# Relu attention with 32-row and 32-column matmul groups, turned outputs, and the experts' rows summed by GpSimd

## The diff under test

The relu attention is written anew, and unrolled over the eight chunks; the tail of a chunk is spread over the next two. The features of a pair of heads use 32 rows of TensorE, four pairs in four row groups; the context and its key sums are formed turned, 32 output columns a pair, in four column groups, then turned once a sequence by a transpose; numerators and denominators come out with the heads on the partitions and 512 tokens along the row, and are divided in that shape into `attn_ta` and `attn_tb`. The parts of the projections that have 64 rows are paired in two row groups. PSUM's ring has six banks. From the third chunk on GpSimd, instead of VectorE, rounds, scales and adds the experts' rows. In the second layer `close_attention` takes the turned rows as they are, without copies or transposes, and is unrolled. The core of the diff (the lines taken out of the relu attention stand in the listing above; its projection of v, the reading of the context by VectorE and the turning transposes are left out here):

```diff
--- before.py
+++ after.py
-def pipeline(eng, turns, start, step, finish):
+def pipeline(eng, turns, start, step, finish, unrolled=False):
     start()
+    if unrolled:
+        chunks = [(u, k) for k in range(turns) for u in range(2)]
+        for n, this in enumerate(chunks):
+            step(this, chunks[n - 1] if n else None, chunks[n + 1] if n + 1 < len(chunks) else None)
+        finish()
+        return
...
+        TURNED = layer == 1
+        if not TURNED:
+            rows = sb("rows", [P, 2, CT, D])
+            rows_ta = sb("rows_ta", [P, 2, CHUNK])
+            rows_tb = sb("rows_tb", [DB + 1, 2, CHUNK])
...
+                if TURNED:
+                    first = (2 * k + u) * CHUNK
+                    rows_a, rows_b = s.attn_ta[:, first:first + CHUNK], s.attn_tb[:, first:first + CHUNK]
+                else:
+                    pe.wait_ge(two["rows_act"][u], START + 2 * (k + 1))
+                    rows_a, rows_b = rows_ta[:, u, :], rows_tb[:, u, :]
...
+                        nc.tensor.matmul(dst, rows_a[:, toks], wo_a[:], start=True, stop=False)
+                        last = nc.tensor.matmul(dst, rows_b[:, toks], wo_b[:], start=False, stop=True)
...
-                if nxt:
+                if nxt and not TURNED:
                     transpose_rows(*nxt)
...
+        HEADS = 2
+        PAIRS = H // HEADS
+        PA = 4
+        R = 32
+        CHUNKS = NT // CT
+        SLOTS = 6
+        PS_X, PS_C = 6, 7
+        LOW, HIGH = slice(0, DB), slice(DB, P)
...
+            def close_experts(c):
+                u = c % 2
+                for j in range(CT):
+                    pool.wait_ge(landed[u][j], 16 * (c // 2 + 1))
+                chunk = slice(c * CT, (c + 1) * CT)
+                nc.gpsimd.tensor_copy(rounded[:], rows[:, u]).then_inc(mixing, 1)
+                pool.wait_ge(mixing, START + 2 * (c - 2) + 1)
+                nc.gpsimd.tensor_tensor(rows[:, u], rounded[:], s.gate[:, 0, chunk].unsqueeze(2).to_broadcast([P, CT, D]),
+                                        ALU.mult).then_inc(mixing, 1)
+                pool.wait_ge(mixing, START + 2 * (c - 2) + 2)
+                nc.gpsimd.tensor_tensor(h[:, chunk, :], h[:, chunk, :], rows[:, u], ALU.add).then_inc(mixed, 1)
+            gather(0)
+            gather(1)
...
+            def features(unit, dst):
+                dve.wait_ge(*full(unit))
+                nc.vector.tensor_scalar(dst, ps[:, bank(unit), :], 0.0, KERNEL_EPS, ALU.max, ALU.add
+                                        ).then_inc(ring_free[bank(unit)], 1)
...
+            def divide(c):
+                num_a, both_b, den_a = (("out", c, i) for i in range(3))
+                cols = slice(c * CHUNK, (c + 1) * CHUNK)
+                if c:
+                    dve.wait_ge(*left(("out", c - 1, 0)))
+                    dve.wait_ge(*left(("out", c - 1, 1)))
+                dve.wait_ge(*full(den_a))
+                nc.vector.reciprocal(inv_a[:], ps[:, bank(den_a), :]).then_inc(ring_free[bank(den_a)], 1)
+                dve.wait_ge(*full(both_b))
+                link(nc.vector.reciprocal(inv_b[:], ps[HIGH, bank(both_b), :]))
+                dve.wait_ge(*full(num_a))
+                dve.wait_ge(*left(den_a))
+                nc.vector.tensor_tensor(s.attn_ta[:, cols], ps[:, bank(num_a), :], inv_a[:], ALU.mult
+                                        ).then_inc(ring_free[bank(num_a)], 1)
+                nc.vector.tensor_tensor(s.attn_tb[0:DB, cols], ps[LOW, bank(both_b), :], inv_b[:], ALU.mult
+                                        ).then_inc(ring_free[bank(both_b)], 1)
+            prepare(0)
+            prepare(1)
+            for c in range(CHUNKS):
+                    features(("kf", c, p), k_feat[:, c % 2, p, :])
+                if c and c % 2 == 0:
+                    read_context(c // 2 - 1)
+                if c + 2 < CHUNKS:
+                    prepare(c + 2)
+                if c >= 2:
+                    divide(c - 2)
+                for p in range(PAIRS):
+                    features(("qf", c, p), q_feat[:, p, c % 2, :])
+            read_context(B - 1)
+            divide(CHUNKS - 2)
+            divide(CHUNKS - 1)
...
+            def project_qk(c):
+                units = [("qk", c, r) for r in range(3)]
+                pe.wait_ge(xt_done, START + 2 * (c + 1))
+                claim(units)
+                dst = [ps[:, bank(unit), :] for unit in units]
+                x = [xt[:, c % 2, w, :] for w in range(2)]
+                nc.tensor.matmul(dst[0], w_full[:, 0, :], x[0], start=True, stop=False)
+                nc.tensor.matmul(dst[1], w_full[:, 1, :], x[1], start=True, stop=False)
+                nc.tensor.matmul(dst[0], w_half[HIGH, 0, :], xt[HIGH, c % 2, 1, :], start=False, stop=True
+                                 ).then_inc(ring_full[bank(units[0])], 1)
+                nc.tensor.matmul(dst[1], w_half[LOW, 1, :], xt[LOW, c % 2, 0, :], start=False, stop=True
+                                 ).then_inc(ring_full[bank(units[1])], 1)
+                nc.tensor.matmul(dst[2], w_half[HIGH, 2, :], xt[HIGH, c % 2, 1, :], start=True, stop=False)
+                nc.tensor.matmul(dst[2], w_full[:, 2, :], x[0], start=False, stop=True
+                                 ).then_inc(ring_full[bank(units[2])], 1)
...
+            def of_pair(p, k):
+                if p < PA:
+                    rows_of = slice(p * R, (p + 1) * R)
+                    return rows_of, feat_a[rows_of, p * P:(p + 1) * P], 1 if k else 0
+                i = p - PA
+                rows_of = slice(k * DB + i * R, k * DB + (i + 1) * R)
+                return rows_of, feat_b[rows_of, k, i * P:(i + 1) * P], 2
+            def q_features(c):
+                for pairs in (range(PA), range(PA, PAIRS)):
+                    claim([("qf", c, p) for p in pairs])
+                    for p in pairs:
+                        rows_of, feat, r = of_pair(p, 0)
+                        unit = ("qf", c, p)
+                        nc.tensor.matmul(ps[:, bank(unit), :], feat, qk[rows_of, c % 2, r, :], start=True, stop=True
+                                         ).then_inc(ring_full[bank(unit)], 1)
+            def k_features(c):
+                for r in range(3):
+                    pe.wait_ge(*left(("qk", c, r)))
+                for pairs in (range(PA), range(PA, PAIRS)):
+                    claim([("kf", c, p) for p in pairs])
+                    for j in range(CT):
+                        toks = slice(j * P, (j + 1) * P)
+                        for p in pairs:
+                            rows_of, feat, r = of_pair(p, 1)
+                            unit = ("kf", c, p)
+                            ins = nc.tensor.matmul(ps[:, bank(unit), toks], qk[rows_of, c % 2, r, toks], feat,
+                                                   start=True, stop=True)
+                            if j == CT - 1:
+                                ins.then_inc(ring_full[bank(unit)], 1)
+            def accumulate(c):
+                b, u = divmod(c, 2)
+                for i in range(2):
+                    pe.wait_ge(*left(("v", c, i)))
+                for p in range(PAIRS):
+                    pe.wait_ge(*left(("kf", c, p)))
+                if c == 0:
+                    pe.wait_ge(zeroed, START + 3)
+                if u == 0:
+                    pe.wait_ge(ctx_copied, START + b)
+                for j in range(CT):
+                    first, final = u == 0 and j == 0, u == 1 and j == CT - 1
+                    toks = slice(j * P, (j + 1) * P)
+                    value = v[:, u, j % 2, j // 2, :]
+                    for group in ([(p, True) for p in range(PA)],
+                                  [(p, True) for p in range(PA, PAIRS)] + [(p, False) for p in range(PA, PAIRS)],
+                                  [(p, False) for p in range(PA)]):
+                        n = 0 if group[0] == (0, True) else 1 if group[0][0] == PA else 2
+                        for i, (p, of_value) in enumerate(group):
+                            w = value[:, p * R:(p + 1) * R] if of_value else ones_v[:]
+                            last = nc.tensor.matmul(ps[i * R:(i + 1) * R, PS_C, n * P:(n + 1) * P], w,
+                                                    k_feat[:, u, p, toks], start=first and n == 0, stop=final,
+                                                    skip_group_check=True)
+                if u == 1:
+                    last.then_inc(accumulated, 1)
...
+            def outputs(c):
+                b, u = divmod(c, 2)
+                units = [("out", c, i) for i in range(3)]
+                pe.wait_ge(context_ready, START + b + 1)
+                for p in range(PAIRS):
+                    pe.wait_ge(*left(("qf", c, p)))
+                claim(units)
+                groups = ([(p, context) for p in range(PA)],
+                          [(p, context) for p in range(PA, PAIRS)] + [(p, k_sums) for p in range(PA, PAIRS)],
```

(190 more changed lines are left out.)

290 lines of the change are left out of this document (67 added, 223 removed).

## The program it belongs to

```python
h = h + _L0_ffn_ref(...)                 # rows rounded to bf16, times their gate
h = h + _L1_attn_ref(_layernorm(h), w_qkv, b_qkv, w_proj, b_proj, projection)
h = h + _L1_ffn_ref(_layernorm(h), ...)

def _L1_attn_ref(x, w_qkv, b_qkv, w_proj, b_proj, projection):   # 12 heads of 16, 64 features each
    q, k, v = ...(x @ w_qkv.T + b_qkv)
    qp = relu((q * d ** -0.25) @ projection.T) + 0.001
    kp = relu((k * d ** -0.25) @ projection.T) + 0.001
    k_sum = kp.sum(axis=2)
    d_inv = 1.0 / einsum('bhnm,bhm->bhn', qp, k_sum)
    context = einsum('bhnm,bhnd->bhmd', kp, v)
    out = einsum('bhnm,bhmd->bhnd', qp, context) * d_inv[..., None]
    return out.transpose(0, 2, 1, 3).reshape(B, N, C) @ w_proj.T + b_proj
```

## The kernel as it stood

| what | value |
|---|---|
| time, median of 3 runs | 1947.22 us (1946.8 to 1950.72) |
| profiled execution, its time / its span | 1955.89 us / 1954.2 us |
| PE busy, whole span | 1668.7 us (85%) |
| DVE busy, whole span | 1102.4 us (56%) |
| relu attention, first transpose to last division | 1116.45 to 1380.67 us |
| idle of PE before that first transpose | 22.26 us |

### Profiler output for the unedited kernel

The page is one execution under the profiler, slowest core; times in us unless marked ns, Lnnn a source line. Parts: engine busy times, 40 slices in busy tenths (PEclk is TensorE's granted clock), DMA queues, the critical chain, the costliest instruction groups (busy, mean ns, idle before and its releaser), DMA issues. The chain is left out here.

```text
span 1954.2 us, 27514 instructions
## 1 busy us (share of the span) xinstructions
PE 1668.7 (85%) x8344; PEld 921.3 (47%) x8345; DVE 1102.4 (56%) x2511; ACT 621.5 (32%) x852; POOL 362.3 (19%) x424
## 2 busy tenths in 40 slices
PE   5759998998999997806999599999784869999992
PEld 3412332332333324703666357676782546666671
DVE  5868997997898942631333345554455323333364
ACT  2402665665666684201111111111111111222220
POOL 5540000000000001143111301000113721111166
PEclk9866998999999998857999789999876989999996
DMA  2486322222222005111111200000500211111133
GB/s 74 143 142 195 68 34 33 33 33 33 30 35 33 1 1 131 67 43 51 40 40 40 63 10 13 12 0 1 167 0 31 77 55 52 52 52 52 45 94 105
DMA packets 85586, 106.55 MB, mean 55 GB/s; under 512 B 10366, under 2 KB 71426, under 8 KB 84482
## 3 DMA queue, kind: packets, MB, share of 16 engines
q1 hardware_dynamic: 73806, 82.14, 17.4%
q0 software_dynamic: 10752, 22.03, 3.7%
q10 hardware_dynamic: 960, 1.57, 0.5%
HBM read 61.58 MB, written 44.14 MB: 54 GB/s over the span
## 5 line engine op out<-in xcount | busy, mean ns | idle before, releaser
L510 DVE TENSOR_REDUCE sa_half_max<-psum 128x1 f32<-128x512 f32 x768 | 494.4, 686 | 66.1 <-PE psum L614 46.0
L568 ACT ACTIVATE sa_probs<-psum 128x1024 f32<-128x1024 f32 x384 | 372.5, 1022 | 169.6 <-PE psum L605 168.0
L614 PE MATMUL psum<-k_stack,q_stack 96*128 96x512 bf16 x768 | 286.8, 412 | 28.5 <-PEq L398 18.4
L605 PE MATMUL psum<-q_stack,k_stack 97*128 97x512 bf16 x768 | 232.6, 387 | 6.1 <-ACT sa_probs L568 5.4
L1327 PE MATMUL psum<-w_e_up_a,ex_xt 128*128 (+1 forms) x576 | 216.5, 519 | 0.0
L614 PEld LDWEIGHTS psum<-k_stack,q_stack 96*128 96x128 bf16 x768 | 75.3, 98 | 285.4 <-issue 153.7
L637 PE MATMUL psum<-sa_probs,sa_v_ext 128*32 128x512 f32 x1536 | 208.1, 614 | 0.6 <-ACT sa_probs L568 0.6
L1191 ACT ACTIVATE ex_silu<-psum 128x384 f32<-128x384 f32 (+1 forms) x144 | 74.9, 520 | 367.3 <-PE psum L1327 363.5
L1212 DVE TENSOR_TENSOR ex_g<-ex_silu,psum 128x384 f32<-128x384 f32 (+1 forms) x144 | 84.6, 591 | 177.8 <-PE psum L1327 174.1
L1343 PE MATMUL psum<-w_e_down,ex_g_t 128*128 (+1 forms) x944 | 174.3, 336 | 0.5 <-DVE ex_g_t L1219 0.5
L1343 PEld LDWEIGHTS psum<-w_e_down,ex_g_t 128*128 128x128 f32 x944 | 153.1, 191 | 43.1 <-issue 43.1
(11 more groups left out here) (210 smaller groups left out, 1975.7 us busy)
## 6 DMA issues: line engine op xcount, KB each, us to landing
ex_x<-x_rows SPq DMA_DIRECT2D x56, 192.0 KB
y_rows<-ex_y SPq DMA_DIRECT2D x56, 192.0 KB, 2.0
q_stack<-qk_parts SPq DMA_DIRECT2D x66, 128.0 KB, 4.6
k_stack<-qk_parts SPq DMA_DIRECT2D x66, 128.0 KB, 7.4
x_rows<-sa_zeros SPq DMA_DIRECT2D x1, 6912.0 KB, 35.2
qk_parts<-ep_parts SPq DMA_DIRECT2D x16, 384.0 KB, 3.2
x_rows<-sa_zeros SPq DMA_DIRECT2D x1, 3840.0 KB, 13.6
qk_parts<-ep_parts SPq DMA_DIRECT2D x16, 192.0 KB, 4.5
```

What stands on the lines that cost most here:

```text
L510: nc.vector.tensor_reduce(half_max[:, g, hd, qt, half:half + 1], slot, AX.X, ALU.max).then_inc(ring_free[r], 1)
L568: nc.scalar.activation(probs[:, st % 2, 2 * pair:2 * pair + 2, :], ps[:, 2 * pair:2 * pair + 2, :], ACT.Exp, scale=SCALE0).then_inc(exp_do ...
L605: last = nc.tensor.matmul(ps[:, hd, :], kst[:, g, hd, kt * P:(kt + 1) * P], qst[:, g, hd, half * HALF:(half + 1) * HALF], start=True, stop ...
L614: last = nc.tensor.matmul(ps[:, 4 + r, :], qst[0:SK, g, hd, qt * P:(qt + 1) * P], kst[0:SK, g, hd, half * 512:(half + 1) * 512], start=Tru ...
```

## A guess before measuring

TensorE bounds the relu attention before the change, VectorE after it; net about 50 us saved there and about 10 us in the TensorE-bound closing stage give 1947 - 60, about 1887 us, 8 times in 10 between 1855 and 1922.

## Timing with the edit

Run time went up by 0.69%.

The kernel after takes 1963.79 us (median of 9 runs, 1960.55 to 1973.76) against 1951.02 us in runs on the same chips: 1.0069 times as long, 95% interval 1.0051 to 1.0088. 1887 us had been forecast.

| what | before | after | change |
|---|---|---|---|
| last copy of the first experts to last division of the relu attention | 1094.2 to 1380.7: 286.4 | 1086.9 to 1377.8: 290.9 | +4.5 |
| closing stage, to its last copy of logits | to 1463.8: 83.1 | to 1472.6: 94.8 | +11.7 |
| all that follows | 490.4 | 490.7 | +0.3 |

What follows compares the result with a forecast made beforehand.

Steps and rivals of the forecast that it cites:

- forecast to become 50 us shorter: Relu attention: about 6 us saved in six chunks, about 12 in each of the first two, tail some 10 longer.
- the 25 forecast: Relu attention: a chunk takes about 25 us instead of 31.4, VectorE's work plus its wait for the next chunk's features.
- That TensorE is the bound of the relu attention, and its chunk falls from 31.4 to between 17 and 22 us: Relu attention: TensorE, busy 62.05 of 62.70 us, gets less work through row groups; its chunk falls to 17 to 22 us.
- The doubt about short passes with a weight load each: Relu attention: the 128-column passes, each with a weight load, were the doubt in TensorE's 17 to 22 us a chunk.
- That the reciprocal gets long, 3.3 us for 512 elements, twice a chunk: Relu attention, VectorE: at 6.2 ns an element, about 3.3 us for 512 elements, adding 6.7 us a chunk.
- That VectorE's chunk is about 21 us and waits add 4, hence 25: Relu attention: VectorE's 17.7 - 2.4 + 6.7 - 0.9 is about 21 us; with the wait for next features, about 25.
- That the first two chunks, which divide nothing, save 12 us each: Relu attention: chunks without a division save about 12 us each, against about 6 us in each of the other six.
- That the closing stage, bound by TensorE, saves 10 us: Closing stage: TensorE-bound at 19.93 of 20 us, it loses row transposes and their copies, about 10 us in all.
- the 0.83 of its row: Closing stage: the TensorE clock of 0.83 in the profile before, cited with 19.93 of 20 us busy.
- The strongest way to the other side: Relu attention: TensorE waits for long divisions, drops to half clock, some 35 us a chunk, about 1965 us; slower given 0.05.
- the chance of being slower, 0.05: Whole kernel: probability given to a slower result, beside 0.93 for faster and 0.02 for the same.
- That GpSimd takes 2.4 us a chunk from VectorE: Relu attention: VectorE gives up three passes over the experts' rows, some 2.4 us a chunk.

## Afterwards

### Why the prediction was wrong

The change was forecast to save about 60 us (1887 us) and made the kernel 0.7% slower, 1963.8 us against 1951.0. The main cause is that the work taken off TensorE came back as waits, and the waits cost it its clock. In the relu attention TensorE and VectorE now take turns. TensorE stands still for 8.06 us behind VectorE's division, returns at half clock (a granted 0.50), and a chunk takes 32.70 us. With matmuls that nobody reads in that pause, and nothing else altered, the granted clock is 1.00 instead of 0.76, the chunk takes 28.00 us and the kernel 1942.5 us, 0.9949 times the time of before. The closing stage, which lost its transposes and copies, grew from 83.1 to 94.8 us while its mean clock fell from 0.79 to 0.63.

In sizes: the relu attention was forecast to become 50 us shorter and grew by 4.5. Of these 54.5 us, 23 are the clock (290.9 us, and 267.9 with the filler), 3.8 are a later start, which the forecast put at nothing, and the rest, some 28 us by subtraction, stays at full clock, where the chunk still took 28.0 us against the 25 forecast. The closing stage was forecast to become 10 us shorter and grew by 11.7.

- *That TensorE is the bound of the relu attention, and its chunk falls from 31.4 to between 17 and 22 us.* Right. At full clock it is busy for 25.26 us of a chunk with the filler, of which the filler is about 7: some 18 us. The doubt about short passes with a weight load each was not needed: 32 of them with 128 columns took 1.17 us. The Trainium skill, "TensorEngine Tiling (Array Packing)", section PSUM Bottleneck, says that after a fourfold gain on TensorE the copy out of PSUM may become the bottleneck. The trace agrees: six q features take some 2 us on TensorE at full clock, and VectorE reads them for 3.68 us.
- *That the reciprocal gets long, 3.3 us for 512 elements, twice a chunk.* Right: 3.354 and 3.359 us. It stands on the path: with a constant written in place of the reciprocals the kernel took 1916.0 us, 48 us less.
- *That VectorE's chunk is about 21 us and waits add 4, hence 25.* This step failed. VectorE's work was 18.95 us in a chunk without the reading of a context, but its waits were 13.75 us (32.70 - 18.95), not 4. Of these 4.7 us are TensorE's half clock, as the filler showed. The other 9 us stay at full clock: 5.6 for the k features of the next chunk, which stand on TensorE behind v, the transposes and the context, 2.4 for ScalarE's square root, which stands behind its copies of q and k, and the rest for the q features. The forecast had only the first of these, at 4 us: it was 9.4 us as the kernel ran and 5.6 at full clock. Another order of TensorE's work was not tried.
- *That the first two chunks, which divide nothing, save 12 us each.* Wrong: they would have taken some 19 us. VectorE read the first k features of chunks 0, 1 and 2 at 1129.23, 1155.43 and 1179.49 us, so those chunks took 26.2 and 24.1 us. Waits for k features of 8.6 and 8.5 us are in them too, and in the first VectorE's normalisation took 5.15 us beside GpSimd's passes.
- *That the closing stage, bound by TensorE, saves 10 us.* Wrong, and for the sign this weighs most: it lost 11.7 us. Before, its chunks took 7.0 us at full clock and up to 10.3 us below it; after, 10.4 us at 0.66. With transposes of the identity put in the old place, one execution showed the same instructions at 7.1 us with a clock of 1.00 and 10.3 us with 0.67, so it is the clock that makes the stage long: at full clock the unrolling and the missing copies cost nothing. The forecast took the 0.83 of its row as a constant of the stage. An estimate from the stage's two mean clocks: 94.8 us at 0.63 would be 75.6 us at the 0.79 of before, so with the old clock some 7.5 us would have been saved, if the whole stage went by the clock. What held the clock down was not isolated: with those transposes the runs scattered from 1951.5 to 1968.6 us, and with more filler the kernel took 1957.1 us, so only 7 us came back.
- *The strongest way to the other side: TensorE at half clock behind the divisions, 35 us a chunk, 1965 us.* The half clock behind the divisions is what happened, but it is only part of the chunk: at full clock the chunk still took 28.0 us, not 17 to 22. That the times agree, 1965 and 1963.8 us, is in part luck: 11.7 us of the loss came from the closing stage, which this way did not name. The mistake was the chance of being slower, 0.05. Before the change the clock was already 0.83 in a row of the closing stage and 0.85 in the first sequence of the relu attention, behind 22 us without work, and the sum itself foresaw that TensorE would wait. The window of that first sequence, with the columns of the other windows (the clock is the third number from the end):

```profile
1116.40:1191.80 75.40, 73.54 (x328) 48.42 (x329) 34.58 (x96) 10.04 (x22) 8.12 (x9) 0.85 0.05 13
```

- *That GpSimd takes 2.4 us a chunk from VectorE.* True and worth nothing here: with these sums back on VectorE the kernel took 1962.5 us against 1963.8, within the noise. VectorE had 5.1 us more to do in the stage, its waits for the square root became 8.8 us shorter and those for k features 4.0 us longer.

### What to carry to other kernels

When a change makes TensorE's work much shorter than that of the engine which feeds on it, work out its time a second time at half clock, with its pauses as the new chain of waits gives them; matmuls put into such a pause tell in one run how much the clock costs. A change of layout that turns a per-token divisor into a full row has to pay for the reciprocal by the element: here 6.7 us a chunk, more than the 4.8 us that VectorE had spent on division and on its sum passes together. Where two engines hand PSUM banks to each other, look at what stands between one engine's result and the other's next input: here VectorE waited 5.6 us a chunk, at full clock, for k features behind v, transposes and context sums. Putting those features first would be the next thing to try; no run shows what it gives.

### What had not been expected of the hardware

- A busy TensorE is not one at full clock: in the closing stage it was busy for 10.30 of 10.30 us at 0.67, and for 7.10 of 7.10 us at 1.00, with the same instructions in one execution.
- VectorE's normalisation of four 128x192 tiles takes 1.25 us with GpSimd idle, and 5.15 us beside GpSimd's passes over the experts' rows. The timelines of the kernel after, of VectorE and of GpSimd:

```profile
1138.06 5.15 DVE L108 TENSOR_SCALAR ra_xn<-h,ra_mv,ra_tmp 128x192 f32<-128x192 f32 x4
```

```profile
1138.83 0.84 POOL L1514 CAST ra_rounded<-ra_rows 128x768 bf16<-128x768 f32 x1
1139.75 1.47 POOL L1516 TENSOR_TENSOR ra_rows<-ra_rounded,gate 128x768 f32<-128x768 bf16 x1
1141.29 1.80 POOL L1519 TENSOR_TENSOR h<-h,ra_rows 128x768 f32<-128x768 f32 x1
1143.37 0.99 POOL L1504 DMA_INDIRECT ra_rows<-y_rows,place  x1 [0.27 <-POOL h L1519]
```

  VectorE ends when GpSimd's last pass does, at about 1143.1 us. The Trainium skill, "GPSIMD Engine Reference", section 1. Specifications, says that GpSimd shares its SBUF interfaces with VectorE and contends with VectorE's instructions of two kinds, those in a mode that uses two ports and those with two inputs from SBUF. The trace agrees that only some are slowed: VectorE's statistics of four tiles took 1.13 us beside GpSimd's addition and 1.13 us with GpSimd idle. In which mode the normalisation ran, no row shows.
- The reciprocal costs the same on 64 partitions as on 128 (3.359 and 3.354 us for 512 elements a partition), about 6.5 ns an element.
